# The second cross attention of a perceiver block worked by query tiles, with its exponentials turned by DMA, and its first context turned by DMA as well

## The chip, the cores and the metric

The kernel runs on one core of a Trainium2 chip. The metric is the device time of one execution in microseconds (us), the median over repeated runs. Five engines work side by side: PE (matmuls, with PEld its weight loads), DVE, ACT, POOL, and SP, which here only issues DMAs. They meet through semaphores.

## The reference, cut to what matters

Two layers, each of cross attention, self attention and a feed-forward, act on x (8 batches of 64 latent tokens, width 256). The change touches only the second layer's cross attention. There each batch has a context of 1601 rows of 192 values:

```python
xn = layer_norm(x, g_x, b_x)
cn = layer_norm(context, g_c, b_c)          # 8 x 1601 x 192
q = (xn @ Wq)   # 16 heads of 64
k = (cn @ Wk)
v = (cn @ Wv)
sim = einsum('bhid,bhjd->bhij', q, k) * scale
attn = softmax(sim, axis=-1)
out = einsum('bhij,bhjd->bhid', attn, v)
return out @ Wo
```

## The kernel before, in words

Keys and values are never formed. The key weights are folded into the queries, so that a batch has 16 x 64 = 1024 folded query rows of 192 values, scored straight against the normed context; the weighted sum is taken over the context rows too, and the value weights come after. Operands are split into two float16 halves. A score takes five matmul passes (high part, low part, and the 64 last values apart), a weighted sum takes three. The 1601 context rows are 13 tiles of 128 (KT = 13; the last has 65).

The stage has two blocks of code, each ending in a barrier of all engines.

The **front block** makes the queries (L2718), folds them (L2727: eight rounds of four products into four PSUM banks), takes each product out as a high half on ACT (L2766) and a low half on DVE (L2810), and prepares the first batch's context: DVE norms it (L2619), ACT and DVE split it (L2748, L2782, L2783), PE turns each tile by products with the identity (L2696 to L2698), and ACT takes the turned tiles out of PSUM (L2753, L2754). The exponentials need a row's maximum. It is estimated ahead by two-pass scores of 4 x 128 queries against a tile, called maxima (PE L2709, 26 of them, taken by DVE at L2788). `tops_beside` puts 12 of them between the folds and `tops_behind` puts 14 after the folds. Then the maxima are turned into a row `q5[DH]` that is subtracted in the score product itself (L2821, L2823, L2740, L2776).

The **loop block** runs over the 8 batches, and in each over 13 context tiles and 2 halves of 512 query rows. `score` (L2903) puts a tile of 128 keys as the stationary operand against 512 queries, so scores lie keys by queries. `exp` (ACT L2952, L2953) writes the exponentials as float32 and as float16; `lo_half` (DVE L2997) makes the low float16 half; `weigh` (L2917, L2919, L2921) uses them as they lie as the stationary operand against the context tile (193 columns, a one in front for the denominator). Meanwhile the next batch is prepared: `stage0`, `root`, `stage1`, `stage2` norm and split its context, SP turns each tile by a transposing DMA of three blocks of 128 x 128 (L2851), ACT copies 64 rows (L2964), and PE and DVE do its 26 maxima (L2880, L2990), which are again spread into `q5`. SP issues its DMAs in program order and waits in that order; two context loads per batch (L273) are among them. The order on PE is written out in `body`.

## Time and profile before

| | us |
|---|---|
| median of 3 runs | 1546.14 (1543.6 to 1546.62) |
| profiled execution, its own time | 1548.14 |
| its span, first to last instruction | 1546.1 |
| PE busy in the span | 1385.0 (90%) |
| DVE, ACT, POOL busy | 1008.9, 761.4, 266.1 |
| the loop block, first matmul to the first DMA issue behind it | 525.2 |
| DMA packets' share of 16 engines over the span, dynamic queue | 19.1% |

The profiled execution is 2.0 us above the median. Busy PE is the time in which any matmul is in flight; a matmul record is longer than the step from one to the next, so costs on PE are read from differences of start times. The granted clock is a share of 2.4 GHz. "SPq" rows show how long SP's sequencer works at one DMA instruction; when the bytes move is shown by the DMA rows.

### The profile page before, as it was taken

The numbers are of one execution on the slowest core, as the hardware profiler recorded it, in microseconds if no ns is written. First come the engines' busy times: TensorE is split into PE (matmuls) and PEld (weight loads), VectorE is DVE, ScalarE is ACT, GpSimd is POOL, SyncE is SP. The second block draws the span as 40 slices with busy tenths as digits, with TensorE's granted clock in tenths as the row PEclk, the third lists the DMA queues.
The fourth block names the chain that finished last, engine by engine and source line by source line (L and its number), as shares of the span: only waits on it lengthen the run. The fifth ranks groups of instructions, "written<-read, shape, count | busy, mean of one in ns | idle before, by whom it ended". The sixth has DMA issues, their size and how long they took to land. (4 is left out here: it accounts for less than half of the span.)

```text
span 1546.1 us, 40157 instructions
## 1 busy us (share of the span) xinstructions
PE 1385.0 (90%) x16479; PEld 1053.7 (68%) x16479; DVE 1008.9 (65%) x2345; ACT 761.4 (49%) x1417; POOL 266.1 (17%) x384
## 2 busy tenths in 40 slices
PE   6999999978967888799999999999998897975798
PEld 4887878845555764477777777777766445765697
DVE  6676766535758738686877778687633246668964
ACT  5676767624426426355555555555453143434521
POOL 3223232203420000021121212112100021110000
PEclk9999999977989999899999999999999899987999
DMA  4113311001036311021212112120004011205400
GB/s 141 50 51 114 96 50 51 7 19 28 22 111 200 116 45 34 1 48 29 50 27 52 42 27 50 30 58 19 17 1 164 5 49 28 89 36 178 150 2 15
DMA packets 93551, 89.03 MB, mean 58 GB/s; under 512 B 47048, under 2 KB 75020, under 8 KB 93372
## 3 DMA queue, kind: packets, MB, share of 16 engines
q1 hardware_dynamic: 93372, 86.48, 19.1%
q8 instruction: 133, 2.18, 0.6%
q14 instruction: 46, 0.38, 0.1%
HBM read 71.86 MB, written 0.52 MB: 47 GB/s over the span
## 5 line engine op out<-in xcount | busy, mean ns | idle before, releaser
L2952 ACT ACTIVATE y<-l1x_psS_loop 128x512 f32<-128x512 f32 (+1 forms) x208 | 124.1, 597 | 215.2 <-PE l1x_psS_loop L2903 211.0
L2917 PE MATMUL l1x_psO_loop<-l1x_c,l1x_eh 128*128 128x193 f16 (+1 forms) x832 | 206.3, 248 | 0.0
L2921 PE MATMUL l1x_psO_loop<-l1x_c,l1x_el 128*128 128x193 f16 (+1 forms) x832 | 206.2, 248 | 0.0
L2919 PE MATMUL l1x_psO_loop<-l1x_c,l1x_eh 128*128 128x192 f16 (+1 forms) x832 | 205.6, 247 | 0.0
L2997 DVE TENSOR_TENSOR l1x_el<-y,l1x_eh 128x512 f16<-128x512 f32 (+1 forms) x208 | 141.5, 683 | 67.6 <-ACT l1x_eh L2953 65.7
L2990 DVE TENSOR_REDUCE l1x_tops<-l1x_psM_loop 128x4 f32<-128x512 f32 (+1 forms) x182 | 120.6, 669 | 53.8 <-PE l1x_psM_loop L2880 53.1
L2903 PE MATMUL l1x_psS_loop<-l1x_qAh,region 128*128 128x512 f16 (+1 forms) x416 | 124.9, 382 | 3.5 <-ACT l1x_eh L2953 2.2
L2953 ACT ACTIVATE l1x_eh<-l1x_psS_loop 128x512 f16<-128x512 f32 (+1 forms) x208 | 123.0, 591 | 0.0
L714 ACT ACTIVATE l0x_e<-l0x_psS,l0x_rn 128x1024 f32<-128x1024 f32 x104 | 110.6, 1110 | 11.8 <-PE l0x_psS L577 9.5
L2624 POOL TENSOR_SCALAR l1x_rstd<-l1x_aggr 128x1 f32<-128x1 f32 x91 | 29.9, 329 | 406.2 <-DVE l1x_aggr L2614 405.8
L2880 PE MATMUL l1x_psM_loop<-region,l1x_qAh 128*128 128x128 f16 (+1 forms) x728 | 98.4, 217 | 0.0
L2880 PE MATMUL l1x_psM_loop<-region,l1x_qSB 128*128 128x128 f16 (+1 forms) x728 | 98.2, 217 | 0.0
L2919 PEld LDWEIGHTS l1x_psO_loop<-l1x_c,l1x_eh 128*128 128x128 f16 (+1 forms) x832 | 82.3, 99 | 8.2
L2917 PEld LDWEIGHTS l1x_psO_loop<-l1x_c,l1x_eh 128*128 128x128 f16 (+1 forms) x832 | 82.0, 99 | 7.9
L489 POOL TENSOR_TENSOR l0x_rn<-l0x_kss,minus_half 128x2 f32<-128x2 f32 x52 | 45.7, 879 | 211.9 <-DVE l0x_kss L771 211.9
L2921 PEld LDWEIGHTS l1x_psO_loop<-l1x_c,l1x_el 128*128 128x128 f16 (+1 forms) x832 | 81.4, 98 | 0.0
L702 ACT ACTIVATE l0x_ksq<-l0x_psP 128x256 f32<-128x256 f32 x104 | 39.8, 382 | 83.6 <-PE l0x_psP L550 82.6
L2903 PE MATMUL l1x_psS_loop<-l1x_q,region 65*128 65x512 f16 (+1 forms) x208 | 79.5, 382 | 0.0
L2903 PE MATMUL l1x_psS_loop<-l1x_qAl,region 128*128 128x512 f16 (+1 forms) x208 | 79.2, 381 | 0.0
L2903 PE MATMUL l1x_psS_loop<-l1x_qSB,region 128*128 128x512 f16 (+1 forms) x208 | 79.1, 380 | 0.0
L2880 PEld LDWEIGHTS l1x_psM_loop<-region,l1x_qAh 128*128 128x128 f16 x728 | 70.1, 98 | 10.7
L577 PE MATMUL l0x_psS<-l0x_qb,l0x_kh 64*128 64x256 f16 x832 | 77.1, 270 | 0.0
(507 smaller groups left out, 3872.1 us busy)
## 6 DMA issues: line engine op xcount, KB each, us to landing
region<-in_c_l_experts SPq DMA_DIRECT2D x32, 512.0 KB, 4.9
region<-in_c_l_experts SPq DMA_DIRECT2D x36, 384.0 KB, 3.9
region<-in_c_ctx SPq DMA_DIRECT2D x8, 672.0 KB, 4.9
l0x_cA<-in_c_ctxT SPq DMA_DIRECT2D x24, 192.0 KB, 2.5
l0x_cB<-in_c_ctxT SPq DMA_DIRECT2D x48, 96.0 KB, 2.7
region<-in_c_ctx SPq DMA_DIRECT2D x8, 576.0 KB, 4.4
l0x_cA<-in_c_ctxT SPq DMA_DIRECT2D x8, 256.0 KB
l0x_cB<-in_c_ctxT SPq DMA_DIRECT2D x16, 128.0 KB
```

The lines of the kernel that those rows point to most:

```text
L489: pool.tensor_tensor(rn[:, at], kss[:, at], core.minus_half[:, 0:2], ALU.pow).then_inc(rnorms, 1)
L577: ins = pe.matmul(psS[:, g % 2, a, c * HQ * N:(c + 1) * HQ * N], k[part, g % 4, cols], qb[part, g // KT, q, c, :, :].rearrange("p h q -> p ...
L714: act.activation(e32[:, g % 4, :], psS[:, g % 2, :, :].rearrange("p a n -> p (a n)"), ACT.Exp, scale=rn[:, g % 4:g % 4 + 1]).then_inc(expe ...
L2880: ins = pe.matmul(ps[:, g * P:g * P + keys], q[:, j, cols], ct[:, slot, m, x * P:x * P + keys], start=(i == 0), stop=(i == 1))
L2903: ins = pe.matmul(psS[0:keys, c * 512:(c + 1) * 512], x[0:rows, s, n, k:k + keys], q[0:rows, bass.ds(b, 1), c * 512:(c + 1) * 512].rearran ...
L2917: pe.matmul(psO[:, o:o + VW], eh[0:keys, e, cols], ch[0:keys, s, n, ONE:LO], start=first, stop=False, skip_group_check=True)
L2919: pe.matmul(psO[:, o + 1:o + VW], eh[0:keys, e, cols], cl[0:keys, s, n, :], start=False, stop=False, skip_group_check=True)
L2921: ins = pe.matmul(psO[:, o:o + VW], el[0:keys, e, cols], ch[0:keys, s, n, ONE:LO], start=False, stop=(n == KT - 1), skip_group_check=True)
L2952: act.activation(e32[0:keys, c, :], ps, ACT.Exp)
L2953: act.activation(eh[0:keys, e, c * 512:(c + 1) * 512], ps, ACT.Exp).then_inc(exped.sem, 1)
L2990: dve.tensor_reduce(tops[:, 4 * c:4 * c + 4, m], bM.bank(job)[:, :].rearrange("p (g k) -> p g k", k=P)[:, :, 0:keys], AX.X, ALU.max).then_ ...
L2997: dve.tensor_tensor(el[0:keys, e, c * 512:(c + 1) * 512], e32[0:keys, c, :], eh[0:keys, e, c * 512:(c + 1) * 512], ALU.subtract).then_inc( ...
```

## The change

The loop block now walks over 64 steps, a step being one tile of 128 query rows (8 per batch) against all 1601 keys, in two halves of 1024 and 577 keys. Queries are the stationary operand and the turned context moves, so scores lie queries by keys: DVE takes the exact row maximum from PSUM along the row, and it goes into the exponential as ACT's bias. Maxima, the spread row, and the copy `c5` are gone. The exponentials now lie the wrong way for `weigh`, so SP turns each step's two float16 halves by two transposing DMAs of 16 and 10 blocks of 128 x 128 (`turn_exps`); `weigh(t - 2)` follows `score(t)`. ACT norms the next context in place of DVE's `stage1`, and scales the result out of PSUM in place of DVE. Scores have six PSUM banks, results two. In the front block PE's turning products, ACT's copies and all maxima are gone, and SP turns the first context by DMA.

```diff
-        self.c5 = core.region[0:65, at:at + KT * P].bitcast(F16).rearrange("p (s n k) -> p s n k", s=2, n=KT)
+        self.spare = core.region[:, at:at + KT * P].bitcast(F16).rearrange("p (n k) -> p n k", k=P)
+        at += KT * P
+        self.rest = core.region[:, at:REGION].bitcast(F16)
...
+    HALF = [range(0, 8), range(8, KT)]
+    KEYS = [8 * P, M - 8 * P]
+    ROOM = [8 * P, (KT - 8) * P]
...
+        e32 = [core.y[:, :, :].rearrange("p a n -> p (a n)"), lsb("e32", [P, KEYS[1]])]
+        e16_0 = lsb("e16", [P, 2, 2, ROOM[0]], F16)
+        e16 = [[e16_0[:, k, :, :] for k in range(2)],
+               [part[:, 0:2 * ROOM[1]].rearrange("p (a n) -> p a n", a=2)
+                for part in (ready.rest, core.yT[:, :, :].rearrange("p c n -> p (c n)").bitcast(F16))]]
...
+        def turn_tile(sp, j, m):
+            nth = j * KT + m
+            turned_tile(sp, nth - 2)
+            sp.wait_ge(c_lo.sem, c_lo.at(j, m))
+            sp.dma_start(ct[:, j % 2, m, :].rearrange("p (c k) -> p c k", k=P), c16[:, j % 2, m, HI:HI + 3 * P],
+                         transpose=True).then_inc(turned[nth % 2], 16)
...
+                sp.wait_ge(q_done, PR)
+                for m in range(KT):
+                    turn_tile(sp, 0, m)
+                    if m in (SPLIT - 1, KT - 1):
+                        load_context(sp, 1, 0 if m < KT - 1 else 1)
...
-                def turn_tile(m):
-                    ps = bT.bank(f"t{m}")
-                    pe.wait_ge(c_lo.sem, c_lo.at(0, m))
-                    pe.wait_ge(bT.taken, bT.free(f"t{m}"))
-                    pe.matmul(ps[:, 0:P], ch[:, 0, m, HI:HI + P], core.ident16[:, :], start=True, stop=True)
-                    pe.matmul(ps[:, P:2 * P], ch[:, 0, m, HI + P:HI + P + 2 * CB], core.ident16[:, :], start=True, stop=True)
-                    pe.matmul(ps[:, 2 * P:3 * P], cl[:, 0, m, 0:P], core.ident16[:, :], start=True, stop=True)\
...
-                for m, c in tops_behind:
-                    maxima(m, c)
...
+            psS, psO = bank("psS", 6), bank("psO", 2)
...
+                def turn_exps(t, h):
+                    first, blocks = 16 * h, ROOM[h] // P * 2
+                    sp.wait_ge(e_split, 2 * t + h + 1)
+                    if t >= 2:
+                        sp.wait_ge(weighed, t - 1)
+                    sp.dma_start(eT[t % 2][:, first:first + blocks, :],
+                                 e16[h][t % 2][:, :, :].rearrange("p a n -> p (a n)"),
+                                 transpose=True).then_inc(e_turned[h][t % 2], 16)
+                for t in range(STEPS):
+                    j = t // G + 1
+                    if t:
+                        turn_exps(t - 1, 1)
+                    for m in coming_tiles(t, 2):
+                        turn_tile(sp, j, m)
+                        if j + 1 < B and m in (SPLIT - 1, KT - 1):
+                            load_context(sp, j + 1, 0 if m < KT - 1 else 1)
+                    turn_exps(t, 0)
+                turn_exps(STEPS - 1, 1)
...
+                def score(t, h):
+                    u, b, cols = 2 * t + h, t // G, slice(t % G * P, (t % G + 1) * P)
+                    if t % G == 0:
+                        for m in (HALF[h][-2], HALF[h][-1]):
+                            turned_tile(pe, b * KT + m)
+                    if u >= 3:
+                        pe.wait_ge(exped, u - 2)
+                    passes = ((qAh, 0, P), (qAh, 2 * P, P), (qAl, 0, P), (qSB, P, P), (q5, P, DH))
+                    for i, (q, x, rows) in enumerate(passes):
+                        for c in range(2):
+                            ms = HALF[h][4 * c:4 * c + 4]
+                            keys = P if ms[-1] < KT - 1 else TAIL
+                            ins = pe.matmul(psS[:, u % 3 * 2 + c, 0:len(ms) * keys].rearrange("p (n k) -> p n k", k=keys),
+                                            q[0:rows, b, cols], ct[0:rows, b % 2, ms[0]:ms[-1] + 1, x:x + keys],
+                                            start=(i == 0), stop=(i == len(passes) - 1))
+                    ins.then_inc(scored, 1)
+                def weigh(t):
+                    s, ps = t // G % 2, psO[:, t % 2, :]
+                    if t >= 2:
+                        pe.wait_ge(out_taken, t - 1)
+                    for h in range(2):
+                        pe.wait_ge(e_turned[h][t % 2], 16 * (t // 2 + 1))
+                        for m in HALF[h]:
+                            keys = P if m < KT - 1 else TAIL
+                            hi, lo = [eT[t % 2][0:keys, block_of(m, k), :] for k in range(2)]
+                            pe.matmul(ps[:, 0:VW], hi, ch[0:keys, s, m, ONE:LO], start=(m == 0), stop=False,
+                                      skip_group_check=True)
+                            pe.matmul(ps[:, 1:VW], hi, cl[0:keys, s, m, :], start=False, stop=False, skip_group_check=True)
+                            ins = pe.matmul(ps[:, 0:VW], lo, ch[0:keys, s, m, ONE:LO], start=False, stop=(m == KT - 1),
+                                            skip_group_check=True)
+                    ins.then_inc(weighed, 1)
+                for t in range(STEPS + 2):
+                    if t < STEPS:
+                        score(t, 0)
+                        score(t, 1)
+                    if t >= 2:
+                        weigh(t - 2)
...
+                def norm(m, j):
+                    slot = j % 2
+                    if j >= 2:
+                        act.wait_ge(weighed, (j - 1) * G)
+                    act.wait_ge(biased.sem, biased.at(j - 1, m))
+                    values = dict(scale=rstd[:, m:m + 1], bias=minus_mean[:, m:m + 1])
+                    act.activation(ch[:, slot, m, HI:LO], raw[:, m, :], ACT.Identity, **values)
+                    act.activation(raw[:, m, :], raw[:, m, :], ACT.Identity, **values).then_inc(c_hi.sem, 1)
+                def exp(t, h):
+                    if h == 0:
+                        act.wait_ge(shifted, t + 1)
+                    if t:
+                        act.wait_ge(e_split, 2 * t + h - 1)
+                    if t >= 2:
+                        act.wait_ge(e_turned[h][t % 2], 16 * (t // 2))
+                    ps, bias = scores_of(2 * t + h), minus_top[:, t % 2:t % 2 + 1]
+                    act.activation(e32[h][:, 0:KEYS[h]], ps, ACT.Exp, bias=bias)
+                    act.activation(e16[h][t % 2][:, 0, 0:KEYS[h]], ps, ACT.Exp, bias=bias).then_inc(exped, 1)
...
+                def maximum(t, h):
+                    dve.wait_ge(scored, 2 * t + h + 1)
+                    dve.tensor_reduce(tops[:, t % 2, h:h + 1], scores_of(2 * t + h), AX.X, ALU.max).then_inc(topped, 1)
+                def shift(t):
+                    dve.wait_ge(topped, 2 * t + 2)
+                    dve.scalar_tensor_tensor(minus_top[:, t % 2:t % 2 + 1], tops[:, t % 2, 0:1], tops[:, t % 2, 1:2],
+                                             minus_one[:, :], ALU.max, ALU.mult).then_inc(shifted, 1)
+                def lo_half(t, h):
+                    dve.wait_ge(exped, 2 * t + h + 1)
+                    dve.tensor_tensor(e16[h][t % 2][:, 1, 0:KEYS[h]], e32[h][:, 0:KEYS[h]], e16[h][t % 2][:, 0, 0:KEYS[h]],
+                                      ALU.subtract).then_inc(e_split, 1)
...
+                for t in range(STEPS + 3):
+                    if t >= 3:
+                        denominators(t - 3)
+                    if t < STEPS:
+                        maximum(t, 0)
+                    if 1 <= t <= STEPS:
+                        lo_half(t - 1, 1)
+                    if t < STEPS:
+                        maximum(t, 1)
+                        shift(t)
+                        for m in coming_tiles(t, 0):
+                            stage0(dve, m, t // G + 1)
+                        for m in coming_tiles(t, 2):
+                            stage2(m, t // G + 1)
+                        lo_half(t, 0)
```

SP's queue in the loop block, before, from the barrier that ends the front block (l1x_c is the split context, region holds the turned one):

```order
L2655 UNCONDITIONAL_BRANCH
L2845 UNCONDITIONAL_BRANCH
L2851 DMA_TRANSPOSE region<-l1x_c 128x3x128 x7
L273 DMA region<-in_c_ctx 128x7x192
L2851 DMA_TRANSPOSE region<-l1x_c 128x3x128 x6
L273 DMA region<-in_c_ctx 128x6x192
L2851 DMA_TRANSPOSE region<-l1x_c 128x3x128 x7
```

And with the change, from the start of the loop block (l1x_e and the second name are the exponentials' halves, region or l1x_eT the turned ones):

```order
L2803 DMA_TRANSPOSE region<-l1x_e 128x16x128
L2803 DMA_TRANSPOSE region<-region 128x10x128
L2803 DMA_TRANSPOSE l1x_eT<-l1x_e 128x16x128
L2803 DMA_TRANSPOSE l1x_eT<-yT 128x10x128
L2680 DMA_TRANSPOSE region<-l1x_c 128x3x128 x3
L2803 DMA_TRANSPOSE region<-l1x_e 128x16x128
L2803 DMA_TRANSPOSE region<-region 128x10x128
L2680 DMA_TRANSPOSE region<-l1x_c 128x3x128 x3
L2803 DMA_TRANSPOSE l1x_eT<-l1x_e 128x16x128
L2803 DMA_TRANSPOSE l1x_eT<-yT 128x10x128
```

Between two batches' context tiles there now stand two transposing DMAs of exponentials per step, 26 blocks in all, in the same queue.

PE in the loop block, before, one score and the first products of one of the next batch's maxima (psM):

```order
L2903 MATMUL l1x_psS_loop<-l1x_qAh,region 128x512 x2
L2903 MATMUL l1x_psS_loop<-l1x_qAl,region 128x512
L2903 MATMUL l1x_psS_loop<-l1x_qSB,region 128x512
L2903 MATMUL l1x_psS_loop<-l1x_q,region 128x512
L2880 MATMUL l1x_psM_loop<-region,l1x_qAh 128x128
L2880 MATMUL l1x_psM_loop<-region,l1x_qSB 128x128
L2880 MATMUL l1x_psM_loop<-region,l1x_qAh 128x128
L2880 MATMUL l1x_psM_loop<-region,l1x_qSB 128x128
```

PE with the change, the second half of one step's score and the first two products of the weighing behind it:

```order
L2838 MATMUL l1x_psS_loop<-region,l1x_qAh 128x512
L2838 MATMUL l1x_psS_loop<-region,l1x_qAh 128x65
L2838 MATMUL l1x_psS_loop<-region,l1x_qAh 128x512
L2838 MATMUL l1x_psS_loop<-region,l1x_qAh 128x65
L2838 MATMUL l1x_psS_loop<-region,l1x_qAl 128x512
L2838 MATMUL l1x_psS_loop<-region,l1x_qAl 128x65
L2838 MATMUL l1x_psS_loop<-region,l1x_qSB 128x512
L2838 MATMUL l1x_psS_loop<-region,l1x_qSB 128x65
L2838 MATMUL l1x_psS_loop<-region,l1x_q 128x512
L2838 MATMUL l1x_psS_loop<-region,l1x_q 128x65
L2852 MATMUL l1x_psO_loop<-l1x_c,region 128x193
L2854 MATMUL l1x_psO_loop<-l1x_c,region 128x192
```

The same five passes stand there, now with keys as moving columns (512 and 65), and no psM product is left; of the weighing only the source of the stationary operand has changed.

DVE at the end of the front block, before:

```order
L2788 TENSOR_REDUCE l1x_tops<-l1x_psM_first 128x4 x3
L2810 SCALAR_TENSOR_TENSOR l1x_qAl<-l1x_psF_first,l1x_gscale,l1x_qAh 128x8x64
L2810 SCALAR_TENSOR_TENSOR l1x_q<-l1x_psF_first,l1x_gscale,l1x_qSB 64x8x64
L2810 SCALAR_TENSOR_TENSOR l1x_qAl<-l1x_psF_first,l1x_gscale,l1x_qAh 128x8x64
L2810 SCALAR_TENSOR_TENSOR l1x_q<-l1x_psF_first,l1x_gscale,l1x_qSB 64x8x64
L2788 TENSOR_REDUCE l1x_tops<-l1x_psM_first 128x4 x17
L2821 TENSOR_REDUCE l1x_top<-l1x_tops 128x8
L2823 TENSOR_SCALAR l1x_shift<-l1x_top 128x8
L2655 UNCONDITIONAL_BRANCH
L2977 UNCONDITIONAL_BRANCH
```

DVE at the same place with the change:

```order
L2781 SCALAR_TENSOR_TENSOR l1x_qAl<-l1x_psF_first,l1x_gscale,l1x_qAh 128x8x64
L2781 SCALAR_TENSOR_TENSOR l1x_q<-l1x_psF_first,l1x_gscale,l1x_qSB 64x8x64
L2781 SCALAR_TENSOR_TENSOR l1x_qAl<-l1x_psF_first,l1x_gscale,l1x_qAh 128x8x64
L2781 SCALAR_TENSOR_TENSOR l1x_q<-l1x_psF_first,l1x_gscale,l1x_qSB 64x8x64
L2687 UNCONDITIONAL_BRANCH
L2903 UNCONDITIONAL_BRANCH
L2934 MEMSET region 128x2x63
L2934 MEMSET yT 128x2x63
L2907 TENSOR_REDUCE l1x_tops<-l1x_psS_loop 128x1 x2
L2911 SCALAR_TENSOR_TENSOR l1x_minus_top<-l1x_tops,l1x_minus_one 128x1
```

The reductions between and behind the low halves are gone, and the last low half stands directly ahead of the barrier; the first instructions behind it fill padding and reduce score rows in PSUM.

## Rows read from the trace of the kernel before

**Rows 1.** Busy time by stretch: length, PE, PEld, DVE, ACT, POOL, clock, DMA share, GB/s.

```profile
651.70:1176.90 525.20, 520.49 (x5048) 392.22 (x5048) 371.10 (x883) 279.48 (x613) 91.26 (x182) 1.00 0.14 33
1400.00:1500.00 100.00, 80.39 (x998) 73.93 (x999) 78.44 (x142) 42.52 (x56) 0.00 (x0) 0.90 0.37 122
```

**Rows 2.** Groups by line, loop block: count | busy us, mean ns | idle before.

```profile
L2997 DVE TENSOR_TENSOR l1x_el<-y,l1x_eh 128x512 f16<-128x512 f32 (+1 forms) x208 | 141.5, 683 | 67.6 <-ACT l1x_eh L2953 65.7
L2952 ACT ACTIVATE y<-l1x_psS_loop 128x512 f32<-128x512 f32 (+1 forms) x208 | 124.1, 597 | 215.2 <-PE l1x_psS_loop L2903 211.0 <-DVE l1x_el L2997 2.2
L2990 DVE TENSOR_REDUCE l1x_tops<-l1x_psM_loop 128x4 f32<-128x512 f32 (+1 forms) x182 | 120.6, 669 | 53.8 <-PE l1x_psM_loop L2880 53.1
L2880 PE MATMUL l1x_psM_loop<-region,l1x_qAh 128*128 128x128 f16 (+1 forms) x728 | 98.4, 217 | 0.0
```

**Rows 3.** Timeline of PE inside the loop block: start us, duration us, instruction.

```profile
701.00 0.25 PE L2917 MATMUL l1x_psO_loop<-l1x_c,l1x_eh 128*128 128x193 f16 x1
702.00 0.25 PE L2917 MATMUL l1x_psO_loop<-l1x_c,l1x_eh 128*128 128x193 f16 x1
...
703.57 0.38 PE L2903 MATMUL l1x_psS_loop<-l1x_q,region 65*128 65x512 f16 x1
703.78 0.22 PE L2880 MATMUL l1x_psM_loop<-region,l1x_qAh 128*128 128x128 f16 x1
...
704.23 0.38 PE L2903 MATMUL l1x_psS_loop<-l1x_qAh,region 128*128 128x512 f16 x1
```

**Rows 4.** The transposing DMA of three blocks: issue ns min/median/max, and landing.

```profile
L2851 SPq DMA_TRANSPOSE region<-l1x_c x91: 1178/1182/1940, 661.4 to 1101.9; - x91
...
DMA to landing us min/median/max: 2.3/2.3/6.2
```

**Rows 5.** Timeline of SP's queue: two neighbours, and the pair used below.

```profile
680.81 1.18 SPq L2851 DMA_TRANSPOSE region<-l1x_c  x1
682.04 0.58 SPq L273 DMA_DIRECT2D region<-in_c_ctx  x1
...
702.81 1.18 SPq L2851 DMA_TRANSPOSE region<-l1x_c  x1
704.04 0.57 SPq L273 DMA_DIRECT2D region<-in_c_ctx  x1
```

**Rows 6.** DMA busy tenths, 702.8 to 704.8 us in 40 slices, and the queue's share.

```profile
DMA  0000000000000000000000014999999984200110
...
DMA packets 416, 0.10 MB, mean 49 GB/s; under 512 B 416, under 2 KB 416, under 8 KB 416
...
q1 hardware_dynamic: 416, 0.10, 24.3%
```

**Rows 7.** DMA busy tenths, 704.0 to 706.0 us in 40 slices.

```profile
DMA  4999999984200110000000000999411900213221
```

**Rows 8.** DVE in the front block: two groups, then three instructions of its timeline.

```profile
L2788 DVE TENSOR_REDUCE l1x_tops<-l1x_psM_first 128x4 f32<-128x512 f32 (+1 forms) x26 | 16.5, 664 | 2.8 <-PE l1x_psM_first L2709 2.8
L2810 DVE SCALAR_TENSOR_TENSOR l1x_qAl<-l1x_psF_first,l1x_gscale,l1x_qAh 128x512 f16<-128x512 f32 x16 | 11.8, 740 | 5.0 <-ACT l1x_qAh L2766 4.9
...
598.96 0.21 DVE L2782 TENSOR_TENSOR l1x_c<-region,l1x_c 128x64 f16<-128x64 f32 x1
...
599.36 0.74 DVE L2810 SCALAR_TENSOR_TENSOR l1x_qAl<-l1x_psF_first,l1x_gscale,l1x_qAh 128x512 f16<-128x512 f32 x1
600.02 0.73 DVE L2810 SCALAR_TENSOR_TENSOR l1x_q<-l1x_psF_first,l1x_gscale,l1x_qSB 64x512 f16<-64x512 f32 x1
```

**Rows 9.** The loop block's first score matmul, and ACT's table load there.

```profile
L2903 PE MATMUL l1x_psS_loop<-l1x_qAh,region x416: 377/379/634, 651.7 to 1169.5; 128*128 128x512 f16 x128, 128*65 128x512 f16 x11
...
L2952 ACT ACT_TABLE_LOAD  x1: 1283/1283/1283, 654.2 to 654.2; - x1
```

**Rows 10.** SP's first issue behind the loop block, and ACT's exponential of 1024 columns elsewhere.

```profile
1176.91 0.35 SPq L3065 DMA_DIRECT2D l1x_wvA<-in_L_xattn_Wv  x1
...
L714 ACT ACTIVATE l0x_e<-l0x_psS,l0x_rn x104: 1105/1113/1117, 26.1 to 318.9; 128x1024 f32<-128x1024 f32 x104
```

More of the change, by code:

```diff
@@ new lines, in stage_l1_cross, with turned_tile @@
+        meaned, biased = Count(sem("meaned"), KT), Count(sem("biased"), KT)
+        scored, topped, exped, e_split = sem("scored"), sem("topped"), sem("exped"), sem("e_split")
+        shifted, weighed, rdenned, out_taken = sem("shifted"), sem("weighed"), sem("rdenned"), sem("out_taken")
+        e_turned = [[sem(f"e_turned{h}{k}") for k in range(2)] for h in range(2)]
+        made = sem("made")
+        turned = [sem(f"turned{k}") for k in range(2)]
+        def turned_tile(eng, n):
+            if n >= 0:
+                eng.wait_ge(turned[n % 2], 16 * (n // 2 + 1))
@@ L2860, in _ @@
+                for t in range(STEPS):
[8 more added lines that the diff above has]
+                turn_exps(STEPS - 1, 1)
             @block.gpsimd
             def _(pool):
-                def body(b, j, slot, turn, more):
-                    for n in range(KT if more else 0):
-                        for m in tiles(n):
-                            root(pool, m, j)
@@ L2926, in body @@
-                def body(b, j, slot, turn, more):
-                    s = 1 - slot
-                    for n in range(KT):
-                        ms = m_jobs(n) if more else []
-                        work = [(score, n, 0), (score, n, 1)] + ([(weigh, n - 1, 0), (weigh, n - 1, 1)] if n else [])
-                        for k in range(max(len(work), len(ms))):
-                            if k < len(ms):
-                                side(ms[k], b, j, slot, turn)
-                            if k < len(work):
-                                what, tile, c = work[k]
-                                what(tile, c, b, s)
-                    weigh(KT - 1, 0, b, s)
-                    if more:
-                        spread_shift(j, turn)
-                    weigh(KT - 1, 1, b, s)
@@ L2984, in stage2 @@
                         .then_inc(c_lo.sem, 1)
-                def take(job, turn):
-                    m, c = [int(v) for v in job[1:].split(".")]
-                    keys = P if m < KT - 1 else TAIL
-                    dve.wait_ge(bM.filled, bM.full(job, turn))
-                    dve.tensor_reduce(tops[:, 4 * c:4 * c + 4, m],
-                                      bM.bank(job)[:, :].rearrange("p (g k) -> p g k", k=P)[:, :, 0:keys],
-                                      AX.X, ALU.max).then_inc(bM.taken, 1)
```

269 lines of the change are left out of this document (41 added, 228 removed).

## The prediction, made before the changed kernel ran

> **What bounds the kernel now.** I read the stretches first. In the loop block, 525.2 us long, PE is busy for 520.5 us at the full clock, while DVE is busy for 371 and ACT for 279 [rows 1]. The groups say the same from the other side: ACT sat idle for 215 us ahead of its exponentials, and 211 of these were ended by PE's scores; DVE waited for ACT and for PE's maxima [rows 2]. So PE is the bound of the loop block, and its work there is what a change can win. What a product costs is a difference of starts: 12 products of the weighing take 1.00 us, 0.0835 each; a pass of 512 columns takes 0.21 (703.57 to 703.78), with the rounding of the stamps 0.21 to 0.22, and I use 0.218; eight maxima take 0.45 us, 0.056 each [rows 3]. Per batch that is 130 x 0.218 = 28.3 for scores, 312 x 0.0835 = 26.1 for the weighing, and 208 x 0.056 = 11.6 for maxima: 66.0 us. Seven such batches and a last one without maxima give 516, and what is left to 525.2 is filling and draining.
>
> Then I read SP's queue, since the change puts work there. A transposing DMA of three blocks keeps SP's sequencer for 1.18 us, 91 times nearly the same [rows 4], and the next instruction begins 0.05 us after its end [rows 5]. So SP does one at a time. Before, 91 x 1.23 us in 525 is nothing that anybody waits for. After, it matters how 1.18 us grows with blocks.
>
> **The change, part by part.**
>
> *PE.* Maxima go: 7 x 11.6 us in the loop. A step's score is five passes over 1601 keys: 15 products of 512 columns, 3.27 us, and 5 of 65 columns, each between nothing and the 0.056 of 128 columns, 0.25 us together. The weighing stays at 39 products, 3.26 us. A step costs PE 6.78 us, a batch 54.2, all 64 steps 434 [rows 3].
>
> *SP.* Each step issues two more transposing DMAs, of 16 and 10 blocks, and the 91 of three blocks stay (13 in each of seven batches), as do 12 context loads. The split of 1.18 us into a fixed part and a part per block is shown by no row alone, since all 91 have three blocks. The bounds are: nothing fixed, 0.393 us a block, so 6.29 + 3.93 = 10.2 us a step; all fixed, 2 x 1.18 = 2.4 us a step. Between them I choose by when the bytes move. The plain DMA is issued at 704.04 for 0.57 us [rows 5], and its first packets are in the slice at 705.25 [rows 7], 0.64 us behind the issue's end. The transposing one is issued at 702.81 and ends at 703.99 [rows 5], yet its first packets are at 703.95 [rows 6], before it ends. If the way from the sequencer to the first packet takes the same 0.64 us, its first piece left at 703.31, 0.50 us into the issue. What follows, 0.68 us, is then the sending of pieces, 0.227 us a block. That gives 0.50 + 3.63 = 4.13 us for 16 blocks and 0.50 + 2.27 = 2.77 us for 10: 6.90 us a step, and 7.00 with the two gaps of 0.05. With the fixed part at 0.57, all that a plain DMA takes, it is 6.42 + 0.10 = 6.5 us; I take this as the near lower bound, and a fixed part of 0.4 (7.6 us, 7.7 with gaps) as the near upper one.
>
> The Trainium skill (DMA: Bandwidth & Descriptors, on faster descriptor generation) gives for chips of this generation 631 cycles for a small DmaTranspose and 262,144 cycles for 8,192 tiles from SBUF to SBUF, with one push per tile, so 32 cycles a tile; its page Trainium Kernel Development and Optimization (NeuronCore Architecture) gives SyncE 1.2 GHz. Three blocks move in 416 packets [rows 6], 26 for each of 16 engines; if 24 of them are one tile each, the page's estimate is (631 + 24 x 32) / 1.2 GHz = 1.17 us, and the row has 1.18. By the page 16 and 10 blocks would take 3.94 and 2.66 us, a step 6.7 with gaps, and the total would come out some 19 us below my sum. So the page speaks against this change, as the row does.
>
> SP's queue in the loop block is then 64 x 7.00 = 448 for exponentials, 91 x 1.23 = 112 for context tiles, 12 x 0.65 = 8 for loads: 568 us. This is more than PE's 434. SP becomes the bound of the stage. A batch with context tiles takes it 56 + 16 + 1.3 = 73 us where it took 66 before.
>
> *Ahead of SP's first issue* stand the first score 3.5, its second maximum and the shift about 1.0, the table load 1.28 [rows 9], two exponentials of 1024 columns at 1.1 [rows 10] and their low half, twice a row of 0.68 at most [rows 2], 1.2: 9.2 us. *Behind its last* stand the landing 1.1 us behind an issue's end (2.3 less 1.18 [rows 4]), 15 products of weighing 1.25, reciprocal, scaling and barrier about 1.2: 3.6. Sum for the loop block: 581 us, against 525.2: +56.
>
> *Does anything hold SP up?* The DMA engines: three blocks take 24.3% of 2 us [rows 6], 0.49 us, so 26 blocks 4.2 us, below the 7.0 of their issue. DVE: a step has reductions and low halves of 1601 columns each, about 1.9 us each by the 0.67 and 0.68 us for 512 [rows 2] less overlap, and the next context's some 1.5 (a pair of 0.40 [rows 8] and about as much for statistics, for 1.6 tiles): 5.3 us. ACT has 3.4 for exponentials [rows 10], 0.4 for the results and 0.8 for norms: 4.6 us. The 16-block DMA of step t waits for `weighed` of t - 2. That hangs on the landing of the 10-block DMA issued at the start of SP's step t - 1 (2.8 + 1.1 us) and on at most 3.3 us of weighing, which is 7 us of the nearly 12 us that lie between. PE's own chain (landing, weighing, next score, maximum, exponential, low half) is some 14 us against two steps. So nothing holds SP; PE waits.
>
> *The front block.* DVE ends the folds. With no maxima in between it goes from the first low half at 599.36 through 32 of them at 0.66 us each (599.36 to 600.02) and five context tiles at 0.40 (598.96 to 599.36, a pair of L2782 and L2783) [rows 8]: 599.4 + 21.1 + 2.0 = 622.5. The loop's first score was at 651.7 [rows 9] and would come at about 622.6 or a little earlier, as the memset of `c5` is gone too. The 26 reductions, 16.5 us, and waits of 7 us and more [rows 8], and the spreading of the shift are what goes: -29. SP's 13 transposes, 16 us, begin at about 597 and are through by 613 under DVE's work.
>
> **Sum.** Against the profiled execution's own 1548.14: +56 - 29 = +27 with the fixed part at 0.50 us, so 1575; at 0.57 the loop block is 64 x 0.48 = 31 shorter, -4, so 1544. Both readings have a ground. A slice of the packets' row is 0.05 us, which is as much doubt in the fixed part; I weigh the packets higher and take a fixed part of 0.52, a step of 6.85 us, +17, which gives 1565. The median is 2.0 lower: 1563.
>
> **Rivals.**
> 1. *The issue hardly grows with blocks; PE stays the bound.* For it: plain issues of any size take about half a microsecond [rows 5]. Against it: the packets that start before the issue ends [rows 5, 6]. Loop block 434 + some 9 for filling and draining = 443, -82, front -29: 1435. It needs SP's step to be below 6.78 - 1.75 (112 of tiles over 64 steps) = 5.0 us. The Trainium skill (Advanced Engine Details and Errata, X-Bar Transpose) says that transposing DMAs are as fast as plain ones; it is this rival if it holds for the sequencer too, and no row bears that out.
> 2. *Front gain eats the loop's loss.* Same mechanism with a fixed part near 0.57: 1541 to 1546, on the other side of my forecast. A step of 6.58 us at SP is the point from which it is no slower.
> 3. *A step costs SP 7.7 us or more* (fixed part 0.4 or less, or issues that wait for the DMA engines behind a context load; one issue of 1.94 us is in the rows [rows 4]): a step of 7.7 us adds 64 x 0.7 to the +27 and gives 1618, one of 10.3, with nothing fixed, 1784.
> 4. *PE's clock falls.* PE would be busy for 54 of 73 us a batch; where it was busy for 80% (1400 to 1500 us) the granted clock was 0.90 [rows 1], a mix of 1.2 and 2.4 GHz. At 0.90 a batch takes PE 60 us, still under 73, and the last batch, where SP takes 56, would lose 4. At a mean of 0.74 PE is level with SP; at 0.68 a batch takes PE 80 us, which costs 7 x 7 and 24 in the last batch: 1636.
>
> **How the numbers follow.** SP-bound at 6.5 to 7.7 us a step 0.80 (of it 0.13 faster by over 0.2%, 0.08 within it); PE-bound rival 1 0.09; rival 3 beyond 7.7 us 0.07; the clock 0.04. The measurement tells about 0.2%, 3 us, from no change. Faster 0.13 + 0.09 = 0.22, same 0.08, slower 0.70. The range is 1538 to 1612: SP at 6.5 us a step (1541) to 7.6 us (1611), and 3 us below for the sum's other terms; 0.09 below and 0.11 above are left out.
>
> **What would show it.** The 16-block DMA's issue near 4.1 us and the 10-block one's near 2.7; SP's queue without waits in the loop block; PE waiting for `e_turned` and busy for some 80%; batches of 70 to 73 us and the last of 55 to 58; the loop's first score near 622. Wrong, if these issues are short, or if PE's waits in the loop are ended by ACT or DVE.

## The result, and the profile after

The changed kernel takes 1493.53 us (1489.38 to 1498.6, 4 runs) beside 1546.38 for the kernel before (1543.6 to 1550.52, 4 runs). The ratio is 0.966, with an interval of 0.962 to 0.970. The forecast of 1563 us, slower, was wrong in its sign.

The profiled execution took 1495.99 us, its span 1494.1, against 1548.14 and 1546.1. The stretches of the kernel after: the loop block, two undisturbed steps of its last batch, and 40 us around the second batch boundary. The columns are length, PE, PEld, DVE, ACT, POOL, clock, DMA share, GB/s, as in [rows 1].

```profile
620.98:1120.11 499.13, 465.68 (x3776) 307.66 (x3776) 337.38 (x750) 334.10 (x567) 148.93 (x364) 0.98 0.77 144
1065.00:1079.16 14.16, 14.16 (x121) 9.37 (x119) 8.16 (x13) 7.92 (x12) 0.00 (x0) 1.00 0.64 122
720.00:760.00 40.00, 36.42 (x292) 24.35 (x290) 24.78 (x52) 23.38 (x40) 7.30 (x19) 0.96 0.93 169
```

PE is the bound of the undisturbed steps: in two of them it is busy for all of 14.16 us. The loop block takes 499.1 us, 26.1 less than before. Its first score comes 30.7 us earlier, at 621.0 where it was at 651.7 [rows 9]. Behind the loop block the same code took 373.9 us against 369.1, so that the span is 52.0 shorter.

SP's issues of the transposing DMAs in the kernel after, issue in ns min/median/max; [rows 4] had 1178 for three blocks.

```profile
L2680 SPq DMA_TRANSPOSE region<-l1x_c x104: 1177/1207/2198, 593.9 to 1050.4; - x104
L2803 SPq DMA_TRANSPOSE region<-l1x_e x32: 1441/2236/4447, 630.9 to 1104.0; - x32
L2803 SPq DMA_TRANSPOSE region<-region x32: 1261/1364/2507, 632.7 to 1106.8; - x32
L2803 SPq DMA_TRANSPOSE l1x_eT<-l1x_e x32: 1441/1854/3599, 637.1 to 1111.1; - x32
L2803 SPq DMA_TRANSPOSE l1x_eT<-yT x32: 1253/1828/2778, 639.0 to 1113.0; - x32
```

The shortest issues are 1.18 us for 3 blocks, 1.25 for 10 and 1.44 for 16: some 1.12 us plus 0.02 a block (10 blocks lie 0.07 us under that line), where I had forecast 4.13 for 16 blocks. In the undisturbed steps of the last batch, which have no context tiles, SP's queue is idle for more than half of the time. Its timeline there:

```profile
1061.55 2.10 SPq L2803 DMA_TRANSPOSE region<-l1x_e  x1
1064.30 1.33 SPq L2803 DMA_TRANSPOSE region<-region  x1
1068.63 1.75 SPq L2803 DMA_TRANSPOSE l1x_eT<-l1x_e  x1
1071.38 1.25 SPq L2803 DMA_TRANSPOSE l1x_eT<-yT  x1
1075.71 1.93 SPq L2803 DMA_TRANSPOSE region<-l1x_e  x1
```

The step is 7.08 us (1061.55, 1068.63, 1075.71), and PE sets it. I had PE at 6.78. Around most batch boundaries it is longer. The maximum of 1024 columns on DVE stands once in each step, so its starts show the steps; from DVE's timeline of the kernel after:

```profile
721.91 1.22 DVE L2907 TENSOR_REDUCE l1x_tops<-l1x_psS_loop 128x1 f32<-128x1024 f32 x1 [0.78 <-PE l1x_psS_loop L2838]
728.99 1.23 DVE L2907 TENSOR_REDUCE l1x_tops<-l1x_psS_loop 128x1 f32<-128x1024 f32 x1 [0.78 <-PE l1x_psS_loop L2838]
737.00 1.22 DVE L2907 TENSOR_REDUCE l1x_tops<-l1x_psS_loop 128x1 f32<-128x1024 f32 x1 [1.71 <-PE l1x_psS_loop L2838]
744.88 1.22 DVE L2907 TENSOR_REDUCE l1x_tops<-l1x_psS_loop 128x1 f32<-128x1024 f32 x1 [1.58 <-PE l1x_psS_loop L2838]
755.62 1.23 DVE L2907 TENSOR_REDUCE l1x_tops<-l1x_psS_loop 128x1 f32<-128x1024 f32 x1 [2.10 <-PE l1x_psS_loop L2838]
```

Steps of 7.08, 8.01, 7.88 and 10.74 us. Over all 64 starts, 20 of the 63 steps are long, and together they are 36.0 us over 7.08 each. The same stretch on SP's queue, and one line each of DVE's, PE's and ACT's timelines:

```profile
722.64 0.57 SPq L275 DMA_DIRECT2D region<-in_c_ctx  x1
723.31 1.19 SPq L2680 DMA_TRANSPOSE region<-l1x_c  x1
724.59 4.45 SPq L2803 DMA_TRANSPOSE region<-l1x_e  x1
729.13 1.35 SPq L2803 DMA_TRANSPOSE region<-region  x1
730.57 4.01 SPq L2680 DMA_TRANSPOSE region<-l1x_c  x3
734.67 1.77 SPq L2803 DMA_TRANSPOSE l1x_eT<-l1x_e  x1
736.53 1.98 SPq L2803 DMA_TRANSPOSE l1x_eT<-yT  x1
738.60 2.63 SPq L2680 DMA_TRANSPOSE region<-l1x_c  x2
741.28 0.57 SPq L275 DMA_DIRECT2D region<-in_c_ctx  x1
741.95 4.02 SPq L2803 DMA_TRANSPOSE region<-l1x_e  x1
...
733.99 1.23 DVE L2916 TENSOR_TENSOR l1x_e<-y,l1x_e 128x1024 f16<-128x1024 f32 x1 [1.38 <-ACT l1x_e L2893]
...
748.24 0.24 PE L2852 MATMUL l1x_psO_loop<-l1x_c,region 128*128 128x193 f16 x1 [1.96 <-DMA region<-l1x_e]
...
748.49 1.11 ACT L2892 ACTIVATE y<-l1x_psS_loop,l1x_minus_top 128x1024 f32<-128x1024 f32 x1 [4.58 <-DMA region<-l1x_e]
```

The first 16-block DMA behind a context load keeps SP for 4.45 and 4.02 us in place of 1.44, and ACT's exponential two steps on waits for 4.58 us, until the second one has landed. In these 40 us the DMA share is 0.93.

Here the queue that was idle for half of the time is the one that is waited for. From 705.10 to 752.31 us SP issues one DMA after the other, with gaps of at most 0.1 us. The low halves that the DMA of 741.95 turns were ready at 735.22 (733.99 + 1.23), and SP came to them 6.7 us later. A step with three context tiles takes SP more than PE's 7.08 us even with no load in it: 8.26 us from 705.10 to 713.36. Over the 55 steps from the first on, SP's issues add up to 344.6 of 423.5 us, 6.3 us a step; over the last six to 3.2 a step.

Two questions were open: what makes a PE step 7.08 us, and what makes the long steps.

### The profile page after: what moved, and what is told of

Same layout as the page of the kernel before. It is cut to its first block and busy times, and to the rows that moved or that the text cites. A ratio compares the mean times of both kernels' runs of the same rounds, so it can differ in the third digit from the quotient of the medians.

```text
span 1494.1 us, 37281 instructions
## 1 busy us (share of the span) xinstructions
PE 1309.9 (88%) x14952; PEld 951.5 (64%) x14952; DVE 955.5 (64%) x2183; ACT 810.1 (54%) x1343; POOL 324.3 (22%) x566
## 5 line engine op out<-in xcount | busy, mean ns | idle before, releaser
L2907 DVE TENSOR_REDUCE l1x_tops<-l1x_psS_loop 128x1 f32<-128x1024 f32 (+1 forms) x128 | 126.4, 987 | 67.0 <-PE l1x_psS_loop L2838 66.1
L2892 ACT ACTIVATE y<-l1x_psS_loop,l1x_minus_top 128x1024 f32<-128x1024 f32 x64 | 71.3, 1114 | 136.9 <-DVE l1x_minus_top L2911 103.2
L2852 PE MATMUL l1x_psO_loop<-l1x_c,region 128*128 128x193 f16 (+1 forms) x416 | 107.6, 259 | 19.5 <-DMA region<-l1x_e 19.5
L2916 DVE TENSOR_TENSOR l1x_e<-y,l1x_e 128x1024 f16<-128x1024 f32 x64 | 78.3, 1223 | 62.7 <-ACT l1x_e L2893 62.7
L2838 PE MATMUL l1x_psS_loop<-region,l1x_qAh 128*128 128x512 f16 (+1 forms) x512 | 109.5, 336 | 5.2 <-ACT l1x_e L2893 3.2
L2852 PE MATMUL l1x_psO_loop<-l1x_c,l1x_eT 128*128 128x193 f16 (+1 forms) x416 | 103.4, 249 | 9.6 <-DMA l1x_eT<-l1x_e 9.6
L2855 PE MATMUL l1x_psO_loop<-l1x_c,region 128*128 128x193 f16 (+1 forms) x416 | 107.3, 258 | 0.0
L2854 PE MATMUL l1x_psO_loop<-l1x_c,region 128*128 128x192 f16 (+1 forms) x416 | 107.3, 258 | 0.0
L2855 PE MATMUL l1x_psO_loop<-l1x_c,l1x_eT 128*128 128x193 f16 (+1 forms) x416 | 103.2, 248 | 0.0
L2854 PE MATMUL l1x_psO_loop<-l1x_c,l1x_eT 128*128 128x192 f16 (+1 forms) x416 | 102.9, 247 | 0.0
L2893 ACT ACTIVATE l1x_e<-l1x_psS_loop,l1x_minus_top 128x1024 f16<-128x1024 f32 x64 | 70.8, 1107 | 0.0
L2838 PE MATMUL l1x_psS_loop<-region,l1x_q 64*128 64x512 f16 (+1 forms) x256 | 65.9, 338 | 0.0
```

The lines of the kernel that those rows point to most:

```text
L2838: ins = pe.matmul(psS[:, u % 3 * 2 + c, 0:len(ms) * keys].rearrange("p (n k) -> p n k", k=keys), q[0:rows, b, cols], ct[0:rows, b % 2, ms[ ...
L2852: pe.matmul(ps[:, 0:VW], hi, ch[0:keys, s, m, ONE:LO], start=(m == 0), stop=False, skip_group_check=True)
L2854: pe.matmul(ps[:, 1:VW], hi, cl[0:keys, s, m, :], start=False, stop=False, skip_group_check=True)
L2855: ins = pe.matmul(ps[:, 0:VW], lo, ch[0:keys, s, m, ONE:LO], start=False, stop=(m == KT - 1), skip_group_check=True)
L2892: act.activation(e32[h][:, 0:KEYS[h]], ps, ACT.Exp, bias=bias)
L2893: act.activation(e16[h][t % 2][:, 0, 0:KEYS[h]], ps, ACT.Exp, bias=bias).then_inc(exped, 1)
```

## The experiments

The changed kernel's own transposing DMAs weren't varied, so no run shows directly what a smaller or a later transposing DMA would do. All experiments are made on a stand-in with plain DMAs in their place; what it keeps of the changed kernel is itself the first result. "SP's issues a step" below is the sum of SP's DMA issues over the 55 steps from the first on, divided by 55: 6.3 us in the changed kernel.

**e1: the stand-in.**

```diff
-            sp.dma_start(ct[...], c16[:, j % 2, m, HI:HI + 3 * P], transpose=True)
+            sp.dma_start(ct[...], c16[:, j % 2, m, HI:HI + 3 * (P + 1)].rearrange("p (c k) -> p c k", k=P + 1)[:, :, 0:P])
...
-                    sp.dma_start(eT[t % 2][:, first:first + blocks, :], e16[h][t % 2][...], transpose=True)
+                    sp.dma_start(eT[t % 2][:, first:first + blocks, 0:P - 1], e16[h][t % 2][...][:, :, 0:P - 1])
...
```

> A stand-in for the changed kernel, on which the other experiments are made: every transposing DMA (exponentials and context tiles) becomes a plain DMA between the same places that copies blocks of 128 rows x 127 or 128 float16 without turning them, so the values are not the reference's; and so that these stay finite the exponential is taken of a thousandth of the score with a shift of zero. Instructions, waits, places and bytes are otherwise those of the changed kernel (packets of 254 or 256 bytes, 26 x 128 of them a step; two small memsets are added). Theory A (PE's own products set the undisturbed step, and the long steps at the batch boundaries come of the DMA engines being shared by a context load and the step's copies, whether turned or not): steps of 7.08 us with the same long ones at the boundaries, time within 10 us of the changed kernel's 1493.5. Theory B (the long steps come of the transposing DMA's own issue and rate): steps of 7.08 us throughout, loop block near 460 us, time about 1455. My prediction's theory (SP's issues rule the step) would have it that with issues of some 0.6 us nothing of SP's is left: also about 1455 or less.

Measured: 1459.19 us (ratio 0.943, 0.941 to 0.945). From the fourth on nearly all steps are 7.08 us; the long ones are 0.7 us over that in all. Theory A fell. The DMA rows of two undisturbed steps, after and then the stand-in, in 40 slices of 0.35 us:

```profile
DMA  7599990000000299999974999920000002999999
...
q1 hardware_dynamic: 6798, 1.71, 63.3%
```

```profile
DMA  4488860000000198888854999700000101978888
...
q1 hardware_dynamic: 6704, 1.69, 49.1%
```

The turned bytes keep the engines busy for 63.3% of 14.16 us where the same bytes, copied, keep them for 49.1%, at the same 205 to 220 GB/s while they flow (the GB/s rows of the two views). A 16-block issue is 0.59 us:

```profile
L2804 SPq DMA_DIRECT2D region<-l1x_e x32: 593/594/600, 633.7 to 1071.7; - x32
```

Plain issues grow too where much stands ahead of them: those of context tiles reach 2.85 us here, those of 10 blocks 3.46. But SP's issues are 3.3 us a step, about half of the changed kernel's. The long steps are a matter of the transposing DMAs, then: of their longer issue, of their longer time on the engines, or of both.

**e2: the tail's weights padded from 64 rows to 128.**

```diff
-        q5 = lsb("q5", [DH, B, HN], F16)
+        q5 = lsb("q5", [P, B, HN], F16)
+                dve.memset(q5[DH:P, :, :], 0.0)
-                    passes = (..., (qSB, P, P), (q5, P, DH))
+                    passes = (..., (qSB, P, P), (q5, P, P))
```

> The stand-in e1_plain with the tail of q (q5, 64 rows) padded with zeros to 128 rows, so that the fifth pass of every score group loads 128 rows of weights like the other four. Theory C (a weight load of 64 rows between loads of 128 rows is not hidden behind the matmuls and costs about 0.1 us at each passage from and to q5, four a step): the undisturbed step falls from 7.08 us to about 6.7, the time is 20 to 26 us below e1_plain. Rival (what a step has over the 6.78 us that I summed comes from the strides of the moving context or from DMA traffic): steps and time as in e1_plain, within 3 us.

Measured: 1453.59 us. The undisturbed step is 6.67 us, as theory C has it, but 21 steps are now longer, 16.6 us in all, and only 6 us of the forecast 20 to 26 are left. PE's timeline of one score's first half and the weight load of its 64-row pass (PEld), in the kernel after and then in e2:

```profile
1082.02 0.59 PE L2838 MATMUL l1x_psS_loop<-region,l1x_qAl 128*128 128x512 f16 x2
1082.45 0.59 PE L2838 MATMUL l1x_psS_loop<-region,l1x_qSB 128*128 128x512 f16 x2
1082.98 0.60 PE L2838 MATMUL l1x_psS_loop<-region,l1x_q 64*128 64x512 f16 x2
1083.52 0.67 PE L2838 MATMUL l1x_psS_loop<-region,l1x_qAh 128*128 128x512 f16 x4
...
1082.98 0.11 PEld L2838 LDWEIGHTS l1x_psS_loop<-region,l1x_q 64*128 64x128 f16 x2 [0.42 <-issue]
```

```profile
1052.52 0.59 PE L2840 MATMUL l1x_psS_loop<-region,l1x_qAl 128*128 128x512 f16 x2
1052.95 0.59 PE L2840 MATMUL l1x_psS_loop<-region,l1x_qSB 128*128 128x512 f16 x2
1053.38 0.59 PE L2840 MATMUL l1x_psS_loop<-region,l1x_q 128*128 128x512 f16 x2
1053.81 0.66 PE L2840 MATMUL l1x_psS_loop<-region,l1x_qAh 128*128 128x512 f16 x4
...
1053.17 0.31 PEld L2840 LDWEIGHTS l1x_psS_loop<-region,l1x_q 128*128 128x128 f16 x2
```

Two products of 512 columns take 0.43 us, but 0.53 and 0.54 ahead of a passage from 128 rows of weights to 64 and back. The weight load shows why: with 64 rows it begins at 1082.98, together with its product; with 128 it begins at 1053.17, 0.21 us ahead of its product at 1053.38, under the one before. With four passages a step this is the 0.41 us. In the kernel before, that pass had 65 rows in both operands, and the product of 128 rows behind it starts 0.21 us later, with no passage to be seen [rows 3]; that is why my sum had none.

**e3: the stand-in without context loads.**

```diff
-                        if j + 1 < B and m in (SPLIT - 1, KT - 1):
-                            load_context(sp, j + 1, 0 if m < KT - 1 else 1)
-            dve.wait_ge(raw_loaded[m >= SPLIT], j * 16 + 16)
+            dve.wait_ge(raw_loaded[m >= SPLIT], 32 if j else 16)
```

> The stand-in e1_plain without the context loads of batches 2 to 7 in the loop (12 DMAs of 576 or 672 KB; later batches are computed from old context). Theory A (load bytes on the DMA engines hold up the copies behind them): if e1_plain has long steps at the boundaries, they go to 7.1 us here and the time falls by the whole excess, 35 to 40 us. Rival D (the long steps come of the next context's extra work on ACT, DVE and SP at the boundary): they stay, and the time is within 5 us of e1_plain.

Measured: 1462.9 us; 0.5 us over 7.08, and the 63 steps take 445.2 us where e1 has 445.4. With no long steps in e1 there was nothing to win: nothing of the stage's time hangs on the loads as long as copies are short. But SP's issues fall from 3.3 to 2.4 us a step, of which the twelve loads' own issues are under 0.2: the other issues are shorter when no load moves beside them.

**e4: SP's queue kept busy.**

```diff
+                    for k in range(blocks // 2):
+                        sp.dma_start(eT[t % 2][:, first + 2 * k:first + 2 * k + 2, 0:P - 1], source[:, 2 * k:2 * k + 2, 0:P - 1])
...
```

> The stand-in e1_plain with each step's exponentials copied by 13 DMAs of two blocks in place of two of 16 and 10: the same bytes and packets, but SP's queue is kept busy. At 0.57 us and a gap of 0.05 for a plain issue, 13 take 8.1 us, 1.4 context tiles another 0.9. This asks whether the rest of my prediction stood, had the issue been as slow as I took it. If SP's issue time is what rules once it exceeds PE's step: steps of about 9.0 us with context tiles and 8.1 in the last batch, loop block near 585 us and time about 1580. If SP's issues overlap PE's step by more than I thought (or 13 small issues cost less each): below 1530.

Measured: 1681.61 us (ratio 1.088, 1.084 to 1.091). SP's timeline in the last batch:

```profile
1246.37 5.24 SPq L2807 DMA_DIRECT2D region<-l1x_e  x8
1251.71 3.26 SPq L2807 DMA_DIRECT2D region<-region  x5
...
1264.50 5.26 SPq L2807 DMA_DIRECT2D region<-l1x_e  x8
1269.85 3.25 SPq L2807 DMA_DIRECT2D region<-region  x5
```

SP issues without a pause, and two steps take 18.13 us, 9.07 each, against the 8.1 expected. The 63 steps take 652.6 us, 10.4 each, and the time is 100 us above the expected 1580. The queue was longer than my sum, not its effect: in the first 55 steps SP makes 794 issues in 576.1 us, one every 0.73 us in place of 0.62. They take 0.64 us each, and the rest is gaps and 17.1 us of waits for the landing of context tiles. So an SP queue longer than PE's step does set the stage's time.

**e5, e6, e7: longer issues, more bytes, both.** The same few lines with other sizes:

```diff
+                    also = [1, 1][h] if t < STEPS - G else 0      # e5; 16 rows. e6: [7, 0], e7: [4, 3], 128 rows
+                        sp.dma_start(scratch[0:16, t % 2, 4 * h:4 * h + also, 0:P - 1], e16[h][t % 2][...][0:16, 0:also, 0:P - 1])
+            sp.dma_start(tile_scratch[0:16, nth % 2, :], c16[0:16, j % 2, m, HI:HI + P])      # e5; e7 with 128 rows
...
```

> The stand-in e1_plain (1459.19 us, no long steps, where the changed kernel had 40 us of them) with a copy of 16 rows of 254 or 256 bytes issued ahead of each copy, of exponentials up to the 56th step and of context tiles, so that each takes SP about 1.2 us in place of 0.59, near the 1.18 to 1.44 us of the transposing DMAs; values as in e1_plain. Theory F (it is the longer issue of the transposing DMAs that makes the long steps at the batch boundaries: SP's queue of exponentials, tiles and loads gets late there): long steps of 8 to 11 us come back, time about 1490. Theory G (it is the time that the turned bytes take on the DMA engines): steps stay at 7.1 us, time within 5 us of e1_plain.

> The stand-in e1_plain with one more copy of 7 blocks of 128 x 127 ahead of each 16-block copy up to the 56th step: 33 blocks a step in place of 26, since the changed kernel's turned blocks took 62.9% of 16 DMA engines over two undisturbed steps and the stand-in's 50.2%. It adds one issue of 0.6 us a step too, but none to the tiles. Theory G (DMA engines' time): the DMA share of a batch goes from 0.76 to 0.9 and more, long steps come back around the context loads, time about 1490. Theory F (issue length): 0.6 us a step more on SP with slack enough: within 8 us of e1_plain.

> The stand-in e1_plain with one more copy of 4 blocks ahead of the 16, of 3 ahead of the 10 and of 1 ahead of each context tile, so that both SP's issue time (about 1.2 us each) and the DMA engines' time are near those of the changed kernel. If the two together are what separates the stand-in (1459) from the changed kernel (1493.5), the long steps are those of the changed kernel and the time is about 1490 to 1500, whichever of theories F and G holds. If it stays below 1470, something else of the transposing DMA makes the long steps.

Measured: 1501.73, 1490.66 and 1532.17 us, with 39.8, 28.5 and 70.7 us in steps over 7.08 (the changed kernel has 36.0, not the 40 of the expectation). Either edit brings the long steps back, around the same batch boundaries; together they add up and overshoot the expected 1490 to 1500. The expected "within 5 us" (G, in e5) and "within 8" (F, in e6) both failed. The stretch from 700 to 760 us in e1, e5 and e6:

```profile
700.00:760.00 60.00, 60.00 (x502) 39.78 (x499) 46.43 (x112) 46.28 (x78) 24.10 (x57) 1.00 0.76 164
```

```profile
700.00:760.00 60.00, 54.92 (x452) 35.59 (x450) 41.85 (x94) 41.60 (x73) 20.27 (x50) 1.00 0.67 158
```

```profile
700.00:760.00 60.00, 57.46 (x469) 38.46 (x468) 42.90 (x100) 42.09 (x74) 21.08 (x51) 0.97 0.87 186
```

e5 loses its time at a DMA share of 0.67, below the 0.76 of e1, so longer issues suffice. e6 loses it at 0.87, but it does not set the engines' time apart from SP's. The median issue of a context tile is 0.59 us as in e1; that of a 10-block copy is not:

```profile
L2813 SPq DMA_DIRECT2D region<-region x32: 593/2104/4398, 634.9 to 1101.4; - x32
```

SP's issues are 5.1 us a step in e6 against 3.3 in e1, of which its own added copy is 0.6. More bytes made the issues longer, so G may act through SP's queue as well. Nor is the sum of the issues the whole measure: e7 has the changed kernel's 6.3 us a step and twice its excess.

**e8: e2 with the tiles spread over six steps.**

```diff
-            coming_tiles = lambda t, later: [m for m in range(KT) if m * 5 // KT == t % G - later] if t < STEPS - G else []
+            coming_tiles = lambda t, later: [m for m in range(KT) if m * 6 // KT == t % G - later] if t < STEPS - G else []
```

> e2_plain_tail128 (1453.59 us; steps of 6.67 us, but one to three a batch of 7.2 to 8.5) with the next context's 13 tiles spread over six of a batch's eight steps in place of five (at most three tiles a step, mostly two). Theory H (with PE's step shorter, the long steps come where three tiles' work on ACT, DVE and SP stands between an exponential and its copy): fewer long steps, 8 to 12 us less, about 1443. Rival I (the way from score to turned exponential and back is simply longer than two steps of 6.67 us, whatever the tiles): within 4 us of 1453.6, or later tiles delay the next batch's first score and it is slower.

Measured: 1437.51 us (ratio 0.928, 0.925 to 0.931), 16 us under e2. Steps over 6.67 sum to 2.3 us where e2 had 16.6. Theory H's forecast came true, and by more than I had expected; SP's issues fall from 3.8 to 2.9 us a step. The edit also moves the second context load one step later, and which of the two wins how much was not tried.

**e9, e10: e5 and e6 without context loads,** by the edit of e3.

> e5_plain_longer_issues (1501.73 us) without the context loads of batches 2 to 7 in the loop (later batches are computed from old context). Theory B (a context load in front of the exponentials' copies makes the long steps): they go, about 1460. Theory F alone (SP's queue of up to three context tiles and two exponentials' copies in one step is too long by itself): they stay nearly as they are, 1490 to 1502.

> e6_plain_more_bytes (1490.66 us) without the same loads. Theory B with G (load and copies together fill the DMA engines: 0.87 of their time in a batch with the loads, about 0.69 without): long steps go, about 1460 to 1463. Rival (the copies of exponentials and tiles alone are enough): over 1480.

Measured: 1476.75 and 1464.16 us; the long steps' sum falls from 39.8 to 18.9 and from 28.5 to 2.9. With more bytes nearly all of the long steps need the load. With longer issues half of them do. The other half stands without any load, at 5.5 us of SP's issues a step (5.9 in e5); I put it down to SP's queue of tiles and copies, as theory F has it.

**e11, e12: e5 and e6 with the tiles over six steps,** by the edit of e8.

> e5_plain_longer_issues (1501.73 us) with the 13 context tiles of the next batch spread over six steps of a batch in place of five (two a step, one step of three). Theory H (three tiles between two copies of exponentials on SP's queue are what makes it late): half or more of the 40 us goes, 1460 to 1480. Rival (the load does it): within 8 us of 1501.7.

> e6_plain_more_bytes (1490.66 us), which has the DMA share and the time of the changed kernel, with the tiles spread over six steps. Theory H: the same bytes are spread better and SP's queue is shorter, the long steps shrink by half, 1470 to 1480. Rival (the load's bytes do it and have no other place): within 5 us of 1490.7.

Measured: 1515.45 and 1469.65 us. e12 wins 21 us, a little past what H gave: its long steps sum to 6.6 us where e6 had 28.5, at a DMA share of 0.88 from 700 to 760 us, no lower than e6's. A high share of the engines is thus not enough for long steps. e11 loses 14: both its theories missed. Seven steps of 11.4 to 14.8 us stand there, one at each batch boundary, and PE's waits from 700 to 1060 us show a new one, a score that waits for the last context tile (region<-l1x_c):

```profile
PE l1x_psS_loop L2849 <- issue: 17.5, 4, 4.7
PE l1x_psO_loop L2863 <- DMA region<-l1x_e: 6.1, 5, 2.6
PE l1x_psS_loop L2849 <- DMA region<-l1x_c: 2.7, 1, 2.7
```

The last tiles are copied one step later, and with slow issues they come too late for the next batch's first score. The list puts only 2.7 us down to that tile, but the 17.5 us named "issue" are the same: at 751.75, for instance, the score starts 0.09 us after the last tile's landing (issued at 749.41, 2.25 us to landing), and so it is at all seven boundaries.

## Why the prediction was wrong, step by step

**The step that failed** is the split of 1.18 us. From "its first packets are at 703.95, before it ends" I inferred that its first piece had left 0.64 us earlier, and got 0.50 us fixed and 0.227 us a block. Three sizes now show 1.12 and 0.02. Packets that move before the issue's end do not mean that the rest of the issue is spent on sending pieces. The bound that I had set beside it, "all fixed, 2 x 1.18 = 2.4 us a step", was the nearer one: the two issues take 2.7 at least, and 3.0 to 3.4 in most steps of the last batch. The Trainium skill (DMA: Bandwidth & Descriptors, faster descriptor generation) led the same way; by its 32 cycles a tile 16 blocks would be the 3.94 us of my estimate, and the rows have 1.44. It gives these cycles for "previous generations" as a whole, the 631 for a transfer from HBM to SBUF, and I used them for a transfer within SBUF. They agreed with the one row that I had, and this made me surer than one size of transfer can.

**The bound.** Rival 1 happened: "the issue hardly grows with blocks; PE stays the bound", to which I gave 0.09. It forecast 1435; it came to 1493.5. Its condition was met on average: SP's issues, tiles included, are 6.3 us a step, under PE's 7.08. It was not met in the steps with three context tiles (8.26 us), and there my forecast mechanism, PE waiting for SP's queue, did act, though not by the growth with blocks. The distance has three parts. *PE's step* was 7.08, not 6.78: the term "15 x 0.218 and 5 of 65 columns" lacked the passages to 64 rows, 64 x 0.3 = 19 us, of which e2 shows the cause on the stand-in, whose step is the same 7.08. Without them the step is 6.67, 0.1 under my sum. *The long steps* are 36 us, of which the prediction had only the words "issues that wait for the DMA engines behind a context load", in rival 3, and no price. The rest is small: 5 us behind the loop block, in code that didn't change. The granted clock was 0.90 in its first 100 us against 0.93, but 0.91 against 0.90 over the whole stretch, so what made the 5 us stays open.

**"Does anything hold SP up?"** The DMA engines' term was right in size: 26 blocks were to take 4.2 us; 63.3% of 14.16 us is 4.5 a step. Wrong was what I compared it with. 4.5 of 7.08 us is an average; a context load beside it takes the share to 0.93. "PE's own chain is some 14 us against two steps": two steps are 14.16 us, so that by my own figures there was no slack, and I should have seen that. It would explain why a 4.45 us issue or 0.6 us more on SP's queue reaches PE; the length of that chain wasn't measured.

**The front block.** -29 forecast, -30.7 measured; the first score "near 622.6", measured 621.0. SP's 13 transposes ran from 593.9 to 614.4, ahead of DVE's last low half at 619.8, as said.

**DVE and ACT.** 8.16 and 7.92 us in two steps without tiles: 4.1 and 4.0 a step, under PE. The clock stood at 0.98 in the loop block; rival 4 did not happen, nor did the idle PE that it supposed.

**That a slow queue would have cost what I said.** e4 bears this part out: with a queue that is busy for nearly the whole loop block, the steps are as long as the queue, 10.4 us. The reasoning from SP's time to the kernel's time stood; its input was wrong.

## What to carry to other kernels

One size of a transfer can't be split into a fixed part and a part per block, however well the split agrees with a page: widen the range to both bounds, or find a second size. Add up a queue for its fullest step, not only for the mean one: 6.3 us a step was under PE's 7.08, and 8.26 in a step with three tiles was not. Where a pipeline's way round is about as long as its number of buffers times the step, price what a burst (here a load of 0.6 MB) adds to that way, not what it adds to the average. A term is worth a look at the form of each operand too: four changes of height, 64 to 128 rows, cost 0.41 us of a 7.08 us step; padding and a wider spread of the side work gave 22 us on the stand-in.

## What the runs showed that I had not expected

- A transposing DMA's issue on SP takes 1.18, 1.25 and 1.44 us at least for 3, 10 and 16 blocks of 128 x 128 float16; a plain one takes at least 0.59 for 3 blocks as for 16.
- An issue grows when much is under way on the DMA engines, a plain one too: 16 turned blocks took 4.45 us behind a load and 1.75 to 2.5 in the last batch's steps, 10 copied blocks up to 4.4 us in e6, and leaving out the loads made the other issues shorter (e3). The issue time of a DMA is thus no constant to sum.
- Turned and copied bytes flowed at about the same rate, 205 to 220 GB/s, yet the turned ones kept the engines busy for 4.5 us a step and the copied ones for 3.5. The Trainium skill (Advanced Engine Details and Errata, X-Bar Transpose) calls transposing DMAs as fast as regular ones; for the rate here the rows agree, for the engines' time and the issue they don't.
- Which of the two, issue or engines' time, weighs how much in the changed kernel itself stays open. On the stand-in longer issues alone gave 40 us of long steps, more bytes gave 28, with longer issues as their consequence, and both together 71; the changed kernel has 36. A version of it with padded tail and a wider spread wasn't tried; e11 warns that the spread can lose where issues are slow.
